# Filler matmuls ahead of the products in every fourth double step of attention

**Profiler page.** The page is one execution under the profiler, slowest core; times in us unless marked ns, Lnnn a source line. Parts: engine busy times, 40 slices in busy tenths (PEclk is TensorE's granted clock), DMA queues, the critical chain, the costliest instruction groups (busy, mean ns, idle before and its releaser), DMA issues.

```text
span 2269.9 us, 50074 instructions; the slowest of 8 cores (2255.6 to 2269.9 us)
## 1 busy us (share of the span) xinstructions
PE 2034.5 (90%) x19344; PEld 1056.3 (47%) x19344; DVE 1267.8 (56%) x2152; ACT 1526.3 (67%) x1607; POOL 85.9 (4%) x114
## 2 busy tenths in 40 slices
PE   3689889999999999996787779999999999999988
PEld 2345555555555555553454333444444444444433
DVE  4345543332332333443453898777778777777772
ACT  3489989999999999996795333444444444444440
POOL 0100000010010000002000000000000000000000
PEclk9899999999999999998898999999999999999999
DMA  7463552442450232119633544333333333333321
GB/s 189 69 84 70 83 87 45 53 98 29 52 79 10 33 47 43 56 56 190 178 112 101 191 160 153 126 130 127 125 122 115 126 120 127 126 130 121 112 94 69
DMA packets 198968, 229.27 MB, mean 101 GB/s; under 512 B 126672, under 2 KB 130768, under 8 KB 198736
## 3 DMA queue, kind: packets, MB, share of 16 engines
q1 hardware_dynamic: 120720, 189.31, 26.3%
q0 software_dynamic: 78016, 36.76, 13.5%
HBM read 211.38 MB, written 54.53 MB: 117 GB/s over the span
## 4 chain that ended last, share of the span: by engine, by line
PE 48%; DVE 20%; issue 12%; ACT 10%; DMA 8%; SPq 1%; DVEq 1%; POOL 0%; ACTq 0%; POOLq 0%
PE ps L785 10%; PE ps L774 8%; PE ps L757 8%; PE ps L738 8%; ACT PT L1114 8%; PE ps L642 5%; PE ps L656 5%; DMA w1s<-w1d 3%; DVE g L1015 3%; DVE nf L1017 3%; DVE g L1012 3%; PE ps L670 2%; ACT g L1131 2%; DMA wv<-wqkv 1%; DVE bst L823 1%
## 5 line engine op out<-in xcount | busy, mean ns | idle before, releaser
L1114 ACT ACTIVATE PT<-ps,gb 128x1024 bf16<-128x1024 f32 x1024 | 1035.2, 1188 | 77.7 <-PE ps L738 77.5
L774 PE MATMUL ps<-xn,w1s 128*128 128x512 bf16 x2048 | 779.2, 382 | 25.4 <-DMA w1s<-w1d 21.7
L785 PE MATMUL ps<-w2b,gbuf 128*128 128x512 bf16 x2048 | 733.9, 380 | 7.0 <-DVE gbuf L1029 6.1
L1130 ACT ACTIVATE g<-nf 128x1024 f32<-128x1024 int16 x128 | 135.3, 1057 | 432.2 <-DVE nf L1003 432.1
L757 PE MATMUL ps<-vt,PT 128*128 128x65 bf16 x8192 | 344.3, 194 | 29.9 <-DVE att L991 21.5
L757 PEld LDWEIGHTS ps<-vt,PT 128*128 128x128 bf16 x8192 | 282.1, 98 | 140.0 <-issue 140.0
L738 PE MATMUL ps<-qp,kp 64*128 64x256 bf16 x4096 | 315.7, 273 | 29.6 <-ACT PT L1114 27.6
L774 PEld LDWEIGHTS ps<-xn,w1s 128*128 128x128 bf16 x2048 | 201.4, 98 | 273.2 <-issue 44.8
L785 PEld LDWEIGHTS ps<-w2b,gbuf 128*128 128x128 bf16 x2048 | 200.6, 98 | 244.5 <-issue 10.4
L642 PE MATMUL ps<-xn,wqk 128*128 128x512 bf16 x1024 | 262.1, 380 | 14.5 <-DMA wqk<-wqkv 13.2
L738 PEld LDWEIGHTS ps<-qp,kp 64*128 64x128 bf16 x4096 | 164.5, 94 | 227.9 <-issue 216.7
(11 more groups left out here) (89 smaller groups left out, 1136.5 us busy)
## 6 DMA issues: line engine op xcount, KB each, us to landing
w1s<-w1d SPq DMA_DIRECT2D x256, 256.0 KB, 4.7
xin<-x1s SPq DMA_DIRECT2D x63, 512.0 KB, 4.8
xin<-x SPq DMA_DIRECT2D x36, 512.0 KB, 5.1
out<-xin SPq DMA_DIRECT2D x32, 512.0 KB, 3.0
x1s<-xin SPq DMA_DIRECT2D x24, 512.0 KB, 2.9
xext<-x SPq DMA_DIRECT2D x16, 512.0 KB, 8.5
wqk<-wqkv POOLq DMA_DIRECT2D x32, 256.0 KB, 8.1
attd<-att SPq DMA_DIRECT2D x128, 64.0 KB, 1.8
```

The lines of the kernel that those rows point to most:

```text
L774: ins = engine.matmul(ps[:, 2 * (k % 2) + h, :], w1s[:, i % 5, dc, :], xn2[:, b % 2, dc, :], start=(dc == 0), stop=(dc == NDC - 1))
L785: ins = engine.matmul(ps[:, plan.bank[unit], :], gbuf[b % 2][:, hm, tt * 128:(tt + 1) * 128], w2b[:, hm, nb * 512:(nb + 1) * 512], start=( ...
L1114: engine.activation(PT[:, n % 6, :].rearrange("q (h n) -> q h n", h=2), ps[:, 2 * sl:2 * sl + 2, :], AF.Exp, bias=gb[:, g:g + 1], scale=SC ...
```

**Timings so far.**

- time, median of 3 runs: 2274.52 us (2271.51 to 2421.26)
- the profiled execution's own time: 2271.44 us
- its span, slowest core: 2269.9 us (cores 2255.6 to 2269.9)
- mean granted TensorE clock, dies: 0.979 and 0.976
- TensorE matmul busy: 2034.5 us (90%)
- ScalarE busy: 1526.3 us (67%)
- VectorE busy: 1267.8 us (56%)
- exponentials (L1114): 1024, busy 1035.2 us

**Task.**

```python
x = x + attention(layernorm(x))      # softmax(q k^T / 8) v, then the projection
h = float2fix(layernorm(x) @ w1 + b1, 8)
h = float2fix(piecewise_linear_gelu(h), 8)
x = x + float2fix(h @ w2 + b2, 8)
```

**Modification.** In the double steps with `d % 4 == 2`, in which a block's first product stands, the two products come after the filler instead of before it. The other double steps keep scores, products, filler. The plan of the filler and the other engines' programs are the same.

```diff
                 scores(2 * d)
                 scores(2 * d + 1)
-                if d >= 2:
+                first_of_block = d % 4 == 2
+                if d >= 2 and not first_of_block:
                     product(2 * d - 4)
                     product(2 * d - 3)
                 for a in fill:
                     item(a)
+                if first_of_block:
+                    product(2 * d - 4)
+                    product(2 * d - 3)
```

**Forecast.** It took TensorE and ScalarE as both nearly full in the attention stage (192.37 and 198.24 of 200 us). Sum: 2274.5 + 8 of stalls - 3 of waits = 2279.5 us; predicted 2279 us, range 2268 to 2291.

**Outcome.** Slower: a run takes 1.2% more time than it did.

| | before | after |
|---|---|---|
| time, median | 2271.51 us (2270.28 to 2421.26, 5 runs) | 2298.46 us (2293.95 to 2301.53, 5 runs) |
| ratio | | 1.0116, 95% interval 1.0099 to 1.0133 |
| the profiled execution's own time | 2271.44 us | 2300.83 us |
| its span, slowest core | 2269.9 us | 2299.3 us |
| mean of the eight cores' spans | 2264.6 us | 2289.5 us |

The kernel became slower by 27 us. In some executions the cores of one die show a lower granted clock and the time is some per cent longer; the 2421.26 us before is one, it is among the five of the median 2271.51 us, and the ratios and the experiments' medians leave such executions out. The attention stage, measured between the exponentials of the table's last row, holds 24.0 of the 25 us that the mean span grew.

The account below looks back on a forecast made before the run.

Parts of the forecast that it names:

- 8 us of stalls: Attention stage: what remains of 25 us of filler stalls after some 17 us go into spare time; added to the time.
- 3 us of waits: Products' waits for att, the normalized block: 3 us credited of 15.8 us, since the late evacuation stands behind the same normalization.
- The direction: Whole kernel: slightly slower, 2274.5 to 2279.5 us; within 2% 0.95, slower by over 2% 0.03, faster by over 2% 0.02.
- the stall that it named: Changed double step just after a filler unit closes: filler in the products' place waits for VectorE's evacuation, 0.39 us.
- the stalls would mostly go into spare time: Attention stage: some 17 us of 25 us of stalls vanish in TensorE's 23.1 us of waits for PT, spread over the stage.
- the number of the stalls: Changed double steps: half of the 128 blocks stall, as the parity of the filler units shifts; 64 x 0.39 = 25 us.
- The size: Each stall: filler stands still from 333.46 to about 333.85 us in the double step looked at, 0.39 us.
- a VectorE that normalizes first and then evacuates: Changed double step after a close: VectorE normalizes, then evacuates the filler bank until 333.09 + 0.69 = 333.78 us.

**Why the prediction was wrong.**

The kernel took 2298.46 us against 2271.51 us before, ratio 1.0116 (1.0099 to 1.0133); the prediction said 2279 us and at most 2291. It added 8 us of stalls and took off 3 us of waits, a change of +5 us; the measured one is +27 us, of which the attention stage holds 24.0. The direction held, and so did the stall that it named; what it made of the stalls' number, and of how much of them would be absorbed, did not.

**The main cause.** In 87 of the 128 changed double steps the filler opens a new unit in the only filler bank just after the unit before it closed. It has to wait for VectorE's evacuation (0.75 us for q or k, 0.69 us for v). Before the change scores and products together ran during this wait; after it only the scores do, and the products follow behind the filler. These double steps became longer by 32.2 us in sum. With the new order in these 87 alone the kernel took 2304.28 us (1.0125, 1.0102 to 1.0148); with it in the other 41 alone 2265.25 us, which is faster than before (0.9966, 0.9949 to 0.9983).

**The first step that failed: the stalls would mostly go into spare time.** The prediction took TensorE's waits for exponentials, 23.1 us, as spare time and let 17 of 25 us of stalls vanish in them. In the 87 double steps TensorE's idle time grew by 38.0 us and 32.2 us of that reached the exponentials, so some 6 us were absorbed; the waits for exponentials stayed at 25.4 us (27.2 before, 200 to 1240 us). The reason is that these waits stand elsewhere. TensorE's idle time before scores on the slowest core, 29.6 us, all stands behind the 111 double steps with light filler (none, a guard sum, a transpose, or fewer than four matmuls); behind the 400 with four filler matmuls there is none. There TensorE sets the pace, by a narrow margin: the exponentials follow each other at 0.995 to 0.996 us at the closest, so ScalarE needs 1.992 us for a double step, and the median double step with q or k filler took 2.007 us. ScalarE, busy 198 of 200 us, was 0.015 us a double step short of being the limit; in 196 of the 511 double steps it still ran at its own spacing (1.991 to 1.995 us). What TensorE can gain as a lead in the light double steps is small as well: from the start of the last matmul of a double step's first scores to the start of their exponential it was 0.37 us at the least and 0.58 us at the 90th percentile, so a lead of some 0.2 us, and behind the 87 it was 0.08 us in the mean. With an exponential of 128 columns more on ScalarE, which makes the double step 2.285 us, the lead behind the 87 was 0.23 us in the mean, and the two orders took 2383.92 and 2382.31 us: where there is a lead, the stall is absorbed.

**The second step that failed: the number of the stalls.** The prediction assumed half of the 128 blocks at 0.39 us, 25 us. The plan of the filler gives 87: guard sums and transposes open and close a unit within one double step, and the parity is not even. The size was nearly right: 38.0 us of new idle time are 0.44 us each. Number and size put the stalls 13 us above the forecast, and the absorption, 6 us and not 17, adds 11 us; with only one of the two errors the prediction's sum would give about 2290 or 2292 us. In the usual double step looked at, the filler started 1.08 us after the scores in both traces; the products had run inside that time, and behind the filler they made the double step 0.49 us longer. With q or k filler on both sides of the step boundary the median loss was 0.49 us, with v filler 0.45 us. The average of 0.37 us is lower, among other things since ten of the 87 open with a transpose and lost 1.0 us together.

**The role of the normalization.** The prediction worked the stall out from a VectorE that normalizes first and then evacuates. In the usual double step that order does not cause it. With the evacuation put ahead of the normalization it started at the same time, the filler waited the same 0.46 us, and the kernel took 2312 us, since att now came late. With the reordering moved to double steps that have no normalization ahead, the kernel took 2295.60 us (1.0097, 1.0066 to 1.0129).

**What held.** The prediction credited only 3 us of the 15.8 us of waits for att, since where the normalization is late the evacuation behind it is late too. That reason held: 12.1 us of the 15.8 stood in four double steps that open a unit just after a close, and there the filler now waits 13.7 us in the products' place. The gain came from the 32 double steps with an open unit, 5.9 us. Stalls of 32.2 us less 5.9 us and 2.3 us elsewhere make the 24.0 us by which the stage grew.

The Trainium skill, on the page "Perfetto Trace Analysis", section "Optimizing Tensor Performance", says that independent matmul groups should rotate through different PSUM banks, so that the evacuation of one overlaps the matmuls of the next. The traces here fit this: with a single filler bank the overlap must come from other work between two units, and where the filler was moved ahead of the products TensorE's idle time grew by 38.0 us. A second bank for the filler was not tried, as scores, products and filler take all eight.

**What to carry to other kernels.**

Work that stands between the end of one unit and the start of the next in the same buffer hides the evacuation; before moving it, compare what stays in between with the evacuation and the signals ahead of it and behind it (here 1.08 us in all) for the step where a unit has just closed, and count these steps in the plan instead of assuming a parity. Spare time counts only where the stall falls: here the waits of 23.1 us stood behind double steps with light filler, and the lead at the 87 stalls was 6.5 us in sum. Two engines that are both over 95% busy are told apart by the smallest spacing of each one's work against the step: a stall on the one that has no lead costs nearly its full length. The order was good where the filler went on with an open unit, so a condition for each step can be worth more than one order for all.

**What the runs showed of the hardware.**

An exponential of 128x1024 is recorded at 1.11 to 1.37 us (1188 ns mean before), yet exponentials start 0.995 us apart at the closest. The mean record fell to 1137 ns after the change, while the number and size of the exponentials stayed the same; so this mean was no measure of what an exponential costs.

VectorE began the evacuation 0.18 us after the next scores had started on TensorE, and the filler began 0.15 us after the recorded end of the evacuation (594.78 - 594.63). These two make 0.33 us of the 1.08 us; the evacuation itself is 0.75 us. A small exponential of 128 columns on ScalarE lengthened the median double step by 2.285 - 2.004 = 0.28 us; its record in the rows shown is 0.95 us long.
